# A two-layer graph network kernel: GpSimd's class product moved into h's low part, tables of a group sooner, and three VectorE operations in another form

**Profiler page.** The page is one execution under the profiler, slowest core; times in us unless marked ns, Lnnn a source line. Parts: engine busy times, 40 slices in busy tenths (PEclk is TensorE's granted clock), DMA queues, the critical chain, the costliest instruction groups (busy, mean ns, idle before and its releaser), DMA issues.

```text
span 515.0 us, 7290 instructions
## 1 busy us (share of the span) xinstructions
PE 485.7 (94%) x2416; PEld 334.0 (65%) x2416; DVE 367.8 (71%) x858; ACT 339.1 (66%) x692; POOL 371.9 (72%) x342
## 2 busy tenths in 40 slices
PE   1974999899999999999999999999999999999996
PEld 0253667667776677767777677767777677776774
DVE  4899797989776977779776978769776764522334
ACT  3844988547778577766778676775778655555551
POOL 0182658666888877787888777787887788778773
PEclk9995899899999999999999999999999999999999
DMA  8892274355656365565565465664624243444424
GB/s 315 305 405 91 81 292 183 146 208 227 257 200 232 152 252 202 233 227 197 194 238 214 192 252 205 246 247 162 251 93 164 86 178 150 164 164 164 163 83 163
DMA packets 27701, 102.74 MB, mean 199 GB/s; under 512 B 2064, under 2 KB 2576, under 8 KB 27664
## 3 DMA queue, kind: packets, MB, share of 16 engines
q1 hardware_dynamic: 27280, 101.23, 51.6%
q0 software_dynamic: 384, 1.05, 0.5%
HBM read 68.72 MB, written 33.55 MB: 199 GB/s over the span
## 4 chain that ended last, share of the span: by engine, by line
PE 86%; DVE 7%; ACT 2%; DMA 2%; POOL 1%; issue 1%; SPq 0%; DVEq 0%; POOLq 0%; ACTq 0%
PE ps L589 46%; PE ps L595 23%; PE ps L619 5%; PE aux L556 5%; PE aux L651 3%; DVE stats L715 2%; DMA xin<-x 2%; PE aux L578 1%; DVE code_r L779 1%; PE ps L626 1%; ACT r L355 1%; PE aux L565 1%; DVE onehot L788 1%; ACT hb L321 0%; POOL h_lo L449 0%
## 5 line engine op out<-in xcount | busy, mean ns | idle before, releaser
L460 POOL TENSOR_TENSOR r_lo<-r,r_hi 128x512 fp32r<-128x512 f32 x128 | 167.7, 1332 | 88.6 <-ACT r_hi L378 84.2
L449 POOL TENSOR_TENSOR h_lo<-hb,h_hi 128x512 fp32r<-128x512 f32 x128 | 166.8, 1326 | 7.9 <-ACT h_hi L341 7.8
L892 DVE SCALAR_TENSOR_TENSOR res<-ps,bias,res 128x512 f32<-128x512 f32 x128 | 90.1, 746 | 66.5 <-PE ps L626 66.4
L321 ACT ACTIVATE hb<-xin,nmean,rstd 128x1024 f32<-128x1024 f32 x64 | 79.0, 1235 | 52.7 <-DVE nmean L736 52.7
L589 PE MATMUL ps<-r_hi,w_hi 128*128 128x512 f32 x256 | 109.7, 429 | 1.9 <-ACT r_hi L370 1.9
L589 PE MATMUL ps<-r_hi,w_lo 128*128 128x512 f32 x256 | 102.6, 401 | 0.0
L589 PE MATMUL ps<-h_hi,w_hi 128*128 128x512 f32 x256 | 101.9, 398 | 0.0
L589 PE MATMUL ps<-h_hi,w_lo 128*128 128x512 f32 x256 | 101.2, 395 | 0.0
L361 ACT ACTIVATE r<-ps,beta 128x512 f32<-128x512 f32 x64 | 43.5, 684 | 63.5 <-PE ps L619 63.5
L715 DVE BATCH_NORM_STATS2 stats<-xin 128x6 f32<-128x512 f32 x128 | 78.9, 676 | 5.4 <-DMA xin<-x 5.4
L595 PE MATMUL ps<-h_lo,w_hi 128*128 128x512 f32 x256 | 73.4, 408 | 0.0
(11 more groups left out here) (87 smaller groups left out, 543.8 us busy)
## 6 DMA issues: line engine op xcount, KB each, us to landing
res<-x SPq DMA_DIRECT2D x32, 1024.0 KB, 4.8
xin<-x SPq DMA_DIRECT2D x31, 1024.0 KB, 7.3
out<-res SPq DMA_DIRECT2D x31, 1024.0 KB, 4.0
xin<-x SPq DMA_DIRECT2D x2, 512.0 KB, 3.8
out<-res SPq DMA_DIRECT2D x4, 256.0 KB, 2.1
w<-w_t SPq DMA_DIRECT2D x1, 256.0 KB, 8.2
cst<-small SPq DMA_DIRECT2D x1, 229.5 KB, 5.5
xg<-x_t,rows POOLq DMA_INDIRECT x8, 5.7
```

The costliest lines, as they stand in the source:

```text
L321: last = nc.scalar.activation(hb[:, a, kf], xin[:, b % NX, kf], ACT.Relu, bias=nmean[:, kf, e:e + 1], scale=rstd[:, kf, e:e + 1], accum_ou ...
L449: last = nc.gpsimd.tensor_tensor(h_lo[:, kf, n], hb[:, b % NH, kf, n], h_hi[:, kf, n].bitcast(F32), ALU.subtract)
L460: last = nc.gpsimd.tensor_tensor(r_lo[:, kf, n], r[:, kf, n], r_hi[:, kf, n].bitcast(F32), ALU.subtract)
L892: nc.vector.scalar_tensor_tensor(res[:, b % NR, m, n], bank[m][:], bias2[:, m:m + 1], res[:, b % NR, m, n], ALU.add, ALU.add).then_inc(out ...
```

**Timings so far.**

- median of 3 runs: 516.86 us (516.5 to 517.17)
- the profiled execution's own time: 516.86 us
- its span, first to last instruction: 515.0 us
- TensorE busy: 485.7 us (94%), 2416 matmuls
- VectorE, ScalarE, GpSimd busy: 367.8, 339.1, 371.9 us (71%, 66%, 72%)
- mean granted TensorE clock: 0.978 of full speed

**Computes.**

```
h = jnp.maximum(_layernorm(x, axis=-1), 0.0)
fv = h.mean(axis=1); sim = nf[:, :, None] * nf[:, None, :]   # nf = fv / |fv|
_, idx = jax.lax.top_k(sim, 9); idx = idx[..., 1:]           # 8 neighbours of each node
A = 1 at idx, symmetric, 1 on the diagonal                   # 1024 x 1024
layer(h, W, b) = (A / deg) @ (h @ W.T + b)
x + layer(relu(layer(h, adj, b1)), adj, b2)
```

**Modification.** GpSimd's `products(t + 1)` moves, for t = 2 to 29, from behind the two instructions of `split_h(t + 2, 0)` to between them. `tables` of a group moves from behind `split_h(t + 2, 0)` to the start of the loop step, ahead of `split_r(t + 1, 0)`. On VectorE, `group_counts` and `group_twin` also sum what they write (`accum_out`) into a new tensor `beside` that nothing reads, and the code of node 0 takes its second operand from `ZERO`, a new column in PSUM that one more small instruction in `top_first` fills, where it read `code` in SBUF before. TensorE's, ScalarE's and the queue engine's programs are the same.

```diff
@@ -135,6 +135,7 @@
         rows = sb("rows", [P, 1], U32)
         xg = sb("xg", [P, S])
         cnt = sb("cnt", [P, 1])
+        beside = sb("beside", [P, 2])
         cnt_d = sb("cnt_d", [P, G * NCLS])
         mix = sb("mix", [P, 2, G, NCLS, NSRC])
         rdeg = sb("rdeg", [P, 2, G, NCLS])
@@ -151,6 +152,7 @@
         aux = pb("aux", [P, 2 * H])
         V2 = aux[:, 0:P]
         STAT = aux[:, P:P + K_TOP]
+        ZERO = aux[:, P + K_TOP:P + K_TOP + 1]
         XT = aux[:, H:H + S].rearrange("p (k q e) -> p k q e", k=KF, q=G)
         X1 = aux[:, H + S:H + S + KF * G * NCLS].rearrange("p (m g c) -> p m g c", m=KF, g=G)
         at = H + S + KF * G * NCLS
@@ -442,10 +444,23 @@
 
         @block.gpsimd
         def _(pool):
-            def split_h(b, h):
+            def products(b):
+                e, gp, g = b % RB, (b // G) % 2, b % G
+                shape = [P, KF, NCLS, NSRC]
+                pool.wait_ge(mix_ready, b // G + 1)
+                pool.wait_ge(r_ready, 2 * nth(b, 1))
+                if b > 0:
+                    pool.wait_ge(src3_ready, b)
+                nc.gpsimd.tensor_tensor(
+                    prod[:], src2[:, :, e].unsqueeze(2).broadcast_to(shape),
+                    mix[:, gp, g].unsqueeze(1).broadcast_to(shape), ALU.mult).then_inc(prod_ready, 1)
+
+            def split_h(b, h, between=None):
                 n = half_of(h)
                 pool.wait_ge(hhi_ready, nth(b, h))
                 for kf in range(KF):
+                    if kf == 1 and between is not None:
+                        products(between)
                     last = nc.gpsimd.tensor_tensor(h_lo[:, kf, n], hb[:, b % NH, kf, n], h_hi[:, kf, n].bitcast(F32),
                                                    ALU.subtract)
                 last.then_inc(hlo_ready, 1)
@@ -502,29 +517,20 @@
             split_h(1, 1)
             tables(0)
 
-            def products(b):
-                e, gp, g = b % RB, (b // G) % 2, b % G
-                shape = [P, KF, NCLS, NSRC]
-                pool.wait_ge(mix_ready, b // G + 1)
-                pool.wait_ge(r_ready, 2 * nth(b, 1))
-                if b > 0:
-                    pool.wait_ge(src3_ready, b)
-                nc.gpsimd.tensor_tensor(
-                    prod[:], src2[:, :, e].unsqueeze(2).broadcast_to(shape),
-                    mix[:, gp, g].unsqueeze(1).broadcast_to(shape), ALU.mult).then_inc(prod_ready, 1)
-
             for t in range(-1, LAST):
+                if t > 0 and (t + 1) % G == 0:
+                    tables((t + 1) // G)
                 if t == 1:
                     gather(1)
                 split_r(t + 1, 0)
-                if t == 1:
-                    products(2)
-                if t >= 0 and t + 2 < NB:
-                    split_h(t + 2, 0)
-                if t > 0 and (t + 1) % G == 0:
-                    tables((t + 1) // G)
-                if t != 1:
+                if 1 < t < LAST - 1:
+                    split_h(t + 2, 0, t + 1)
+                else:
+                    if t == 0:
+                        split_h(2, 0)
                     products(t + 1)
+                    if t == 1:
+                        split_h(3, 0)
                 split_r(t + 1, 1)
                 if t >= 0 and t + 2 < NB:
                     split_h(t + 2, 1)
@@ -741,7 +747,8 @@
                 nc.vector.memset(fv[:, N:], PAST)
                 dve.wait_ge(fv_copied, 2 * k + 2)
                 nc.vector.max(best[:], fv[:, 0:N]).then_inc(dve_top, 1)
-                nc.vector.tensor_scalar(STAT, fv[:, 1:K_TOP + 1], 0.0, 6.0, ALU.is_equal, ALU.add).then_inc(static_ready, 1)
+                nc.vector.tensor_scalar(STAT, fv[:, 1:K_TOP + 1], 0.0, 6.0, ALU.is_equal, ALU.add)
+                nc.vector.tensor_scalar(ZERO, fv[:, 0:1], 0.0, 4.0, ALU.is_equal, ALU.add).then_inc(static_ready, 1)
                 nc.vector.tensor_scalar(code[:], fv[:, 0:N], 0.0, 4.0, ALU.is_equal, ALU.add).then_inc(zero_ready, 1)
 
             def top_next(k):
@@ -780,7 +787,7 @@
                                                ALU.min, ALU.add).then_inc(code_ready, 1)
                 nc.vector.scalar_tensor_tensor(code_r[:, 0:K_TOP], fv[:, 1:K_TOP + 1], 0.0, STAT, ALU.min,
                                                ALU.add).then_inc(code_ready, 1)
-                nc.vector.scalar_tensor_tensor(code_r[:, N - 1:N], fv[:, 0:1], 0.0, code[:, 0:1], ALU.min,
+                nc.vector.scalar_tensor_tensor(code_r[:, N - 1:N], fv[:, 0:1], 0.0, ZERO, ALU.min,
                                                ALU.add).then_inc(code_ready, 1)
 
             def group_onehot(k):
@@ -790,12 +797,14 @@
 
             def group_counts(k):
                 dve.wait_ge(counted, k + 1)
-                nc.vector.tensor_scalar(cnt_d[:], c_("pick_n"), cnt[:], None, ALU.mult).then_inc(cntd_ready, 1)
+                nc.vector.tensor_scalar(cnt_d[:], c_("pick_n"), cnt[:], None, ALU.mult, ALU.add,
+                                        accum_out=beside[:, 0:1]).then_inc(cntd_ready, 1)
 
             def group_twin(k, i):
                 q = slice(64 * i, 64 * i + 64)
                 o = slice(64 - 64 * i, 128 - 64 * i)
-                last = nc.vector.tensor_scalar(onehot[o, k % 2, 1], code_r[q], c_("cls")[q], None, ALU.is_equal)
+                last = nc.vector.tensor_scalar(onehot[o, k % 2, 1], code_r[q], c_("cls")[q], None, ALU.is_equal, ALU.add,
+                                               accum_out=beside[o, 1:2])
                 if i == 1:
                     last.then_inc(onehot_ready, 1)
 
```

**Outcome.** The edit saved 0.75% of the run time.

The changed kernel takes 512.76 us (median of 4 runs, 512.6 to 513.67), the kernel before 517.01 in the same measurement: a ratio of 0.9925, 95% interval 0.991 to 0.9941. The forecast was 512.5. The profiled execution has a span of 510.8 us against 515.0.

A forecast was written before the change was run, and what follows sets the result against it. TensorE was taken to bound the kernel, so only its waits and slowed work count. Terms −2.45 − 2.1 − 0.64 + 0.8 = −4.4 us on 516.86 gave 512.5 us, range 510.8 to 515.2.

The forecast's parts named there:

- Group 1's counts: Near 95 us: VectorE's forms no longer wait for GpSimd, so batch 3's class terms start sooner; gain 2.45 us, between 0 and 3.0.
- half a microsecond: Expected wait of TensorE at batch 3's class terms, since VectorE would then be the late one.
- TensorE's own 3.0: Upper bound at batch 3's class terms: TensorE itself would be 3.0 us earlier, 1.88 plus 1.13 from the kept clock.
- The product: Loop, groups 2 to 6: product starts one `h_lo` instruction sooner, removing 0.42 us of late `tab` each; gain 2.1 us.
- The tables sooner: Near the end, group 7: tables ahead of `r_lo` remove the class terms' wait; gain 0.64 us, bounds 0 and 0.7.
- Group 0's twins: At the start: twins with sums take 2.60 instead of 1.51 us, delaying masks and all behind; loss 0.8, bounds 0.7 to 1.2.
- The slack of `h_lo`: Loop: second half of `h_lo` ends 0.48 us later, leaving 1.4 us before TensorE takes it; rival that it blocks, chance 0.06.
- The instruction for `ZERO` at the start: New small VectorE instruction ahead of L745: delays the path at the start by under 0.1 us.
- The forms did free VectorE: Opposing rival: `cnt_d` and L783 wait as before and the twins are longer; 514.9 us, chance 0.08.
- the product's gain stayed: Opposing rival: the product's gain falls away because VectorE's other work makes `tab` late; 514.6 us, chance 0.14.
- no short gap made the clock fall: Opposing rival: TensorE's clock falls at group 1's short gaps; 513.1 us, or 513.6 at the later wait; chance 0.10.
- more than I counted: Rival: TensorE's 3.0 us gained in full, plus further tenths where `tab` is late in other steps; 511 us, chance 0.12.

The follow-up runs named there:

- d: The changed kernel with node 0's flag (`ZERO`) held in a tensor of its own in SBUF instead of PSUM; 513.46 us, ratio 0.9939 to the kernel before.
- g: The changed kernel with the counts' product (`cnt_d`) written without the sum beside it; 512.04 us, ratio 0.9907 to the kernel before.
- h: The changed kernel with all twins written without the sum; 510.92 us, ratio 0.9885 to the kernel before.
- e: c, with VectorE's `class_terms(3)` moved ahead of group 1's second twin; 510.55 us, ratio 0.9871 to the kernel before.
- a: The changed kernel with GpSimd's product put back behind both instructions of `split_h`, tables still sooner; 514.54 us, ratio 0.9949 to the kernel before.
- b: The kernel before with only GpSimd's new order (product between the halves, tables sooner), VectorE as before; 513.48 us, ratio 0.9932 to the kernel before.
- i: The changed kernel with a group's tables put back to just ahead of the first product that reads them; 512.17 us, ratio 0.9898 to the kernel before.
- c: The changed kernel with only group 0's two twins written without the sum; 511.38 us, ratio 0.9889 to the kernel before.
- f: e, with VectorE's `top_mark` moved behind the next step's table; 509.37 us, ratio 0.9856 to the kernel before.
- l: f, with GpSimd's second half of batch 1's h low part moved behind group 0's tables; 510.55 us, ratio 0.9873 to the kernel before.

**Why the prediction was right.**

*Group 1's counts, −2.45.* Measured −2.40 to batch 5's class terms and −2.45 to batch 3's, with the wait of 0.45 that I expected as half a microsecond: from batch 2's class terms to batch 3's it is 16.10 us (103.22 − 87.12), where it was 18.55 (104.54 − 85.99). That VectorE sets the end there, and not TensorE's own 3.0, is shown by d, g, h and e: each tenth on VectorE's path comes back in the end. The parts were right one by one. Against before, the code gained 1.18 − 0.14 = 1.04 (forecast 1.03), `cnt_d` 1.10 − 0.25 = 0.85 (0.85), the twins 2.76 − 2.55 = 0.21 (0.16): 2.10 in place of 2.04. The rest is TensorE's: before, it began the class terms 0.42 behind the end of `src` (104.12), and now it begins 0.06 behind it:

```profile
104.54 0.62 PE L651 MATMUL aux<-w,src 128*16 128x128 f32 x8
```

Taken back in the changed kernel the same forms cost 1.03, 0.66 and 0.48. That is another question: beside GpSimd's instructions as they now fall, plain counts take 0.92 and not 1.10, and plain twins 3.03 and not 2.76. The clock kept its upper level; that an idle of up to 1.30 leaves it there is shown by g, h and d, behind the 2.15 of before it was at the lower one.

*The product, 5 × 0.42 = −2.1.* Measured 2.02 by taking it back (a): five steps of 0.40. In b, which has the sooner tables as well, the stretch gains 2.29. The slack of `h_lo` held: no idle of TensorE in the loop ends with `h_lo`, and outside the five steps the changed kernel and a take the same time.

*The tables sooner, −0.64.* The size was about right (−0.72 to the end, of which 0.64 is the wait), the edit it was put down to not alone: i has it without the sooner tables. In my sum it did no harm, since I had given the product nothing at the tail; but as a step "the tables give 0.64" is wrong, and with the product between the halves they give nothing.

*Group 0's twins, +0.8.* Measured +0.87 at the masks (c takes 0.85 of it back), within the bounds of 0.7 to 1.2. But the step from there, that the whole kernel behind them is later by as much, did not hold: TensorE runs at the lower clock there, and at an equal moment of the rise a and d are only +0.47 behind at batch 2's class terms. If the rise comes where it came before, the term of 0.8 was too large by 0.3. The instruction for `ZERO` at the start moved `rows` by 0.02 (6.80 us behind the first maximum against 6.78).

*The rivals.* The forms did free VectorE, the product's gain stayed, no short gap made the clock fall, and nothing came of more than I counted in the changed kernel; f shows that these further tenths exist, but for another edit. Not foreseen was the scatter of the clock's rise in group 0: one profiled execution can't carry a sum to better than some 0.9 us, and the close agreement of the span (−4.2 against −4.4) is partly luck; the second profile's span is −5.3. At an equal rise the columns add up to 0.47 − 2.40 − 2.27 − 0.72 = −4.9 (an estimate). The medians, −4.25 and −4.57, do not depend on one execution. What a part of 0.7 us or less does was read from the traces, counted between places of TensorE's program; the medians alone would not have told it.

**What to carry to other kernels.**

Before giving a VectorE instruction the form that GpSimd can't hold up, look at what runs beside each of its calls: the sum beside the twins paid 0.48 us where GpSimd's long instructions ran beside them, and put the masks back by 0.85 where they did not, and a form can be chosen per call (c). On a path that one engine sets without a break, durations add up one to one, so first ask which instruction on it is needed later than its place says: moving a twin and `top_mark` off the path (e, f) brought 1.47 us more without changing one instruction. Where two edits serve the same wait (tables and product at the tail), undo each alone before crediting either.

**What the runs showed of the hardware.**

- VectorE's codes with two SBUF operands waited out two GpSimd instructions in a row: 3.70 us against 1.22, the difference being the 2.49 of GpSimd's two (l against f).
- The form with the sum is slower when nothing disturbs it: 64 x 1024 in 1.27 against 0.75 us (two plain ones in 1.51 in f), and 32 columns in 0.24 against 0.23.
- A PSUM operand showed no cost of its own: 143 to 151 ns, against 149 at the least and 154 in the median with both operands in SBUF (d).
- The moment of the clock's rise in group 0 moved by 2.13 us between two executions of one kernel, which made a difference of 0.90 us in time.
- The granted clock stayed at its upper level behind idle stretches of 0.92, 1.06 and 1.30 us (g, h, d) and was at the lower one behind 2.15 us (before).
